# Graph attention on 8 cores: parameter products moved forward, vectors read with step 0, one group of own scores ahead of the second block of transposes, first loads from contiguous memory

### Which function is being tuned?

```python
# x (8192, 128) f32, adj (8192, 8192) int32, W (128, 128), a_vec (256,), b_W (128,), b_a (1,)
h = node_features @ W.T + b_W
a1, a2 = (a_vec[:D_OUT], a_vec[D_OUT:])
e = (h @ a1)[:, None] + (h @ a2)[None, :] + b_a[0]
e = jnp.where(e > 0, e, 0.2 * e)
scores = jnp.where(adjacency_matrix > 0, e, jnp.float32(NEG_INF))
attention = jax.nn.softmax(scores, axis=1)
h_prime = attention @ h
# around it:
x = _layernorm(x + _L0_gnn_ref(x, adj, W, b_W, a_vec, b_a), axis=-1)
```

### What was edited?

- The `repeated` buffer, a copy of three parameter vectors into 128 columns each, is gone. Where TensorE needs a vector in all columns, it reads one column with step 0.
- The products of W with a_vec run on TensorE right behind the arrival of the parameters, ahead of the product that makes the index column for `ident`. The product with b_W runs there too, and ScalarE computes `e0` there instead of behind the second block of turned tiles. W times a1 is kept as one column, not as 128.
- VectorE copies `w2_row` before it makes `ident`.
- `own_scores(0)`, the scores of own tiles 0 and 1, runs before tiles 4 to 7 are turned.
- The first adjacency pair and the first x group are laid out in memory so that each of their halves is one contiguous block; the tiles on the chip are the same. A load of one half still writes 128 partitions.

```diff
-        repeated = sb("repeated", [P, 3, P], F32)
-        w1_col = sb("w1_col", [P, P + 1], F32)
+        w_cols = sb("w_cols", [P, 2], F32)
...
+        def halves(block):
+
+            return block.rearrange("(k q) (h r) -> k (q h) r", k=2, h=2)
...
-                sp.dma_start(x_all[:, lo:hi, :].rearrange("p t d -> p (t d)"),
-                             x_groups[g, :, at * DA:(at + hi - lo) * DA]).then_inc(x_in[r], 16)
+                rows = x_groups[g] if g > 0 else halves(x_groups[0])[at // QUAD]
+                sp.dma_start(x_all[:, lo:hi, :].rearrange("p t d -> p (t d)"), rows).then_inc(x_in[r], 16)
...
-                        sp.dma_start(adj_ring[:, 0, k * R:(k + 1) * R], adj_t[0, :, k * R:(k + 1) * R]).then_inc(first_in[k], 16)
+                        sp.dma_start(adj_ring[:, 0, k * R:(k + 1) * R], halves(adj_t[0])[k]).then_inc(first_in[k], 16)
...
-            act.wait_ge(w_ps, 3)
-            nc.scalar.copy(w1_col[:], psum[:, 5, 0:P + 1]).then_inc(w1_sb, 1)
+            act.wait_ge(w_cols_ps, 1)
+            nc.scalar.copy(w_cols[:], psum[:, 5, 0:2]).then_inc(w_cols_sb, 1)
+            act.wait_ge(e0_ps, 1)
+            nc.scalar.activation(e0[:, 0:1], psum[:, 1, 0:1], ACT.Identity, bias=par[:, COLS + 3:COLS + 4]).then_inc(e0_step, 1)
+            act.wait_ge(e0_step, 1)
+            nc.scalar.activation(e0[:, 1:2], psum[:, 1, 1:2], ACT.Identity, bias=e0[:, 0:1]).then_inc(e0_step, 1)
...
             turned_tiles(1)
-            act.wait_ge(w_ps, 4)
-            nc.scalar.activation(e0[:, 0:1], psum[:, 5, 0:1], ACT.Identity, bias=par[:, COLS + 3:COLS + 4]).then_inc(e0_step, 1)
-            act.wait_ge(e0_step, 1)
-            nc.scalar.activation(e0[:, 1:2], psum[:, 5, 1:2], ACT.Identity, bias=e0[:, 0:1]).then_inc(e0_step, 1)
...
-                nc.tensor.matmul(psum[:, 2 + n // 2, cols], w1_col[:, 0:P], xt_own[:, n * 256:(n + 1) * 256],
+                nc.tensor.matmul(psum[:, 2 + n // 2, cols], w_cols[:, 0:1].to_broadcast([P, P]), xt_own[:, n * 256:(n + 1) * 256],
...
             keep_busy(2)
+            pe.wait_ge(params_in, 16)
+            nc.tensor.matmul(psum[:, 7, 0:D], par_part(COLS + 1, 1).to_broadcast([P, P]), par_part(W_AT), start=True, stop=True).then_inc(w2_ps, 1)
+            nc.tensor.matmul(psum[:, 5, 0:2], par_part(W_AT), par_part(COLS, 2), start=True, stop=True).then_inc(w_cols_ps, 1)
+            nc.tensor.matmul(psum[:, 1, 0:2], par_part(COLS + 2, 1).to_broadcast([P, P]), par_part(COLS, 2), start=True, stop=True).then_inc(e0_ps, 1)
             pe.wait_ge(consts, 3)
             pe.wait_ge(index_step, 8)
             nc.tensor.matmul(psum[:, 6, 16:17], index_row[:], mean_of[:, 0:1], start=True, stop=True).then_inc(index_ps, 1)
             keep_busy(2)
-            pe.wait_ge(params_in, 16)
-            pe.wait_ge(repeats, 1)
-            nc.tensor.matmul(psum[:, 7, 0:D], repeated[:, 1, :], par_part(W_AT), start=True, stop=True).then_inc(w_ps, 1)
-            nc.tensor.matmul(psum[:, 5, 0:P], par_part(W_AT), repeated[:, 0, :], start=True, stop=True).then_inc(w_ps, 1)
-            nc.tensor.matmul(psum[:, 5, P:P + 1], par_part(W_AT), par_part(COLS + 1, 1), start=True, stop=True).then_inc(w_ps, 1)
             pe.wait_ge(ident_made, 1)
             turn_tiles(0)
...
-            turn_tiles(1)
-            pe.wait_ge(w1_sb, 1)
-            nc.tensor.matmul(psum[:, 5, 0:2], repeated[:, 2, :], par_part(COLS, 2), start=True, stop=True).then_inc(w_ps, 1)
+            pe.wait_ge(w_cols_sb, 1)
             for n in range(R // 256):
+                if n == 1:
+                    pe.wait_ge(e0_step, 2)
+                    turn_tiles(1)
                 pe.wait_ge(xt_sb, n // 2 + 1)
                 own_scores(n)
...
-            dve.wait_ge(params_in, 16)
-            nc.vector.tensor_copy(repeated[:], par_part(COLS, 3).rearrange("p (k a) -> p k a", a=1).to_broadcast([P, 3, P])).then_inc(repeats, 1)
+            dve.wait_ge(w2_ps, 1)
+            nc.vector.tensor_copy(w2_row[:], psum[:, 7, 0:D]).then_inc(w2_sb, 1)
             dve.wait_ge(index_ps, 1)
             nc.vector.tensor_copy(index_col[:], psum[:, 6, 16:17]).then_inc(index_sb, 1)
...
-            dve.wait_ge(w_ps, 1)
-            nc.vector.tensor_copy(w2_row[:], psum[:, 7, 0:D]).then_inc(w2_sb, 1)
             dve.wait_ge(w2_sb, 1)
```

More of the change, by code:

```diff
@@ L150, in gat_rows @@
         index_step, index_ps, index_sb, ident_made = sem("index_step"), sem("index_ps"), sem("index_sb"), sem("ident_made")
-        consts, busy_set, repeats = sem("consts"), sem("busy_set"), sem("repeats")
-        w_ps, w2_sb, w1_sb, e0_step, s1_ps, s1_sb, s1_col_ps = (sem(n) for n in (
-            "w_ps", "w2_sb", "w1_sb", "e0_step", "s1_ps", "s1_sb", "s1_col_ps"))
+        consts, busy_set = sem("consts"), sem("busy_set")
+        w2_ps, w_cols_ps, e0_ps, w2_sb, w_cols_sb, e0_step, s1_ps, s1_sb, s1_col_ps = (sem(n) for n in (
+            "w2_ps", "w_cols_ps", "e0_ps", "w2_sb", "w_cols_sb", "e0_step", "s1_ps", "s1_sb", "s1_col_ps"))
         s2_done, first_top, tops_ps, tops_step, tops_done = (sem(n) for n in (
@@ L308, in _ @@
                             sp.wait_ge(far_read, n)
-                        sp.dma_start(adj_ring[:, 0, :], adj_t[n % PAIRS]).then_inc(far_adj, 16)
+                        if n % PAIRS == 0:
+                            sp.dma_start(adj_ring[:, 0, :].rearrange("p (k r) -> p k r", k=2), adj_t[0].rearrange("(k q) (h r) -> (q h) k r", k=2, h=2)).then_inc(far_adj, 16)
+                        else:
+                            sp.dma_start(adj_ring[:, 0, :], adj_t[n % PAIRS]).then_inc(far_adj, 16)
                 for b in range(BLOCKS):
@@ L521, in _ @@
             for b in range(BLOCKS):
-                last = nc.tensor.matmul(psum[:, 6, 2 * b:2 * b + 2], xt_own[:, b * P:(b + 1) * P], w1_col[:, P - 1:P + 1], start=True, stop=True)
+                last = nc.tensor.matmul(psum[:, 6, 2 * b:2 * b + 2], xt_own[:, b * P:(b + 1) * P], w_cols[:], start=True, stop=True)
             last.then_inc(s1_col_ps, 1)
@@ L1054, with halves_in_order @@
     x_groups = x_groups.reshape(groups, P, GROUP * DA)
+    def halves_in_order(block):
+        return block.reshape(P, 2, -1).transpose(1, 0, 2).reshape(P, -1)
     params = _np.ascontiguousarray(_np.concatenate([
@@ L1060 @@
         own = slice(c * rows, (c + 1) * rows)
+        adj_t = _np.ascontiguousarray(_np.roll(adj[own], -c * rows, axis=1).reshape(rows, pairs, PAIR, P).transpose(1, 3, 2, 0)).reshape(pairs, P, PAIR * rows)
+        x_own = _np.roll(x_groups, -c, axis=0)
+        adj_t[0], x_own[0] = halves_in_order(adj_t[0]), halves_in_order(x_own[0])
         in_maps.append({
-            "adj_t": _np.ascontiguousarray(_np.roll(adj[own], -c * rows, axis=1).reshape(rows, pairs, PAIR, P).transpose(1, 3, 2, 0)).reshape(pairs, P, PAIR * rows),
-            "x_groups": _np.roll(x_groups, -c, axis=0),
+            "adj_t": adj_t,
+            "x_groups": x_own,
             "params": params,
```

### Where does the old version spend its time?

How to read it: one execution, slowest core, us unless ns; L and a number is a source line. 1 busy time by engine, 2 the same in 40 slices (tenths; PEclk the granted TensorE clock), 3 DMA queues, 4 the chain that set the end, 5 groups by cost and what they waited for, 6 DMA issues and landing times.

```text
span 149.9 us, 4194 instructions; the slowest of 8 cores (148.4 to 149.9 us)
## 1 busy us (share of the span) xinstructions
PE 136.2 (91%) x1612; PEld 124.4 (83%) x1612; DVE 134.8 (90%) x369; ACT 126.0 (84%) x167; POOL 11.1 (7%) x25
## 2 busy tenths in 40 slices
PE   4997999979998699999999999999999999999720
PEld 1886899978887699899999999999999999999610
DVE  6659799999999999999999999999999896499970
ACT  3377999879987999999997999999999997257740
POOL 2000302002020002000300040030000000000000
PEclk9999599999999999999999999999999999999985
DMA  5899999999999999999999999999999600001111
GB/s 89 132 310 394 318 300 326 327 349 314 349 335 351 348 332 332 329 343 356 292 328 358 345 334 341 332 330 339 312 335 365 232 13 0 4 2 35 35 48 24
DMA packets 7507, 38.76 MB, mean 259 GB/s; under 512 B 832, under 2 KB 2112, under 8 KB 3520
## 3 DMA queue, kind: packets, MB, share of 16 engines
q1 hardware_dynamic: 7488, 38.51, 77.9%
HBM read 37.98 MB, written 0.52 MB: 257 GB/s over the span
## 4 chain that ended last, share of the span: by engine, by line
PE 45%; DVE 20%; issue 3%; ACT 1%; DVEq 0%; ACTq 0%
PE psum L533 23%; PE psum L531 22%; DVE masks L740 2%; DVE edge L735 2%; DVE high L853 2%; DVE masks L745 2%; DVE scrap L654 2%; DVE y L874 2%; DVE num L860 2%; DVE prod L680 2%; DVE stats L879 1%; DVE parts L703 1%; DVE mv L889 1%; DVE rden L865 1%; DVE mv L884 0%
## 5 line engine op out<-in xcount | busy, mean ns | idle before, releaser
L531 PE MATMUL psum<-parts,masks 128*128 128x258 f16 x512 | 119.8, 275 | 4.2 <-DVE masks L745 3.3
L533 PE MATMUL psum<-parts,masks 128*128 128x129 f16 x1024 | 119.9, 223 | 0.0
L533 PEld LDWEIGHTS psum<-parts,masks 128*128 128x128 fp8e4 x1024 | 100.6, 98 | 7.2
L358 ACT ACTIVATE sign<-s_row,s_neg 128x1024 int8<-128x1024 f32 x63 | 68.6, 1137 | 0.0
L531 PEld LDWEIGHTS psum<-parts,masks 128*128 128x128 fp8e4 x512 | 50.8, 99 | 6.0 <-DVE masks L745 3.6
L376 ACT ACTIVATE edge<-adj_ring 128x1024 int8<-128x1024 int32 x25 | 26.1, 1044 | 1.5 <-DMA adj_ring<-adj_t 1.5
L740 DVE SCALAR_TENSOR_TENSOR masks<-edge,sign 128x512 uint32<-128x512 uint32 (+1 forms) x33 | 22.4, 678 | 2.8 <-ACT edge L376 2.3
L735 DVE TENSOR_SCALAR edge<-adj_ring 128x1024 uint8<-128x1024 int32 (+1 forms) x31 | 24.7, 795 | 0.0
L745 DVE SCALAR_TENSOR_TENSOR masks<-edge,masks 128x512 uint32<-128x512 uint32 (+1 forms) x33 | 22.3, 675 | 0.3
L680 DVE TENSOR_TENSOR prod<-x_all,vk 128x1032 f32<-128x1032 f32 (+1 forms) x17 | 19.8, 1169 | 0.1
L703 DVE SCALAR_TENSOR_TENSOR parts<-prod,parts 128x1032 f16<-128x1032 f32 (+1 forms) x17 | 19.8, 1166 | 0.0
(11 more groups left out here) (87 smaller groups left out, 68.6 us busy)
## 6 DMA issues: line engine op xcount, KB each, us to landing
adj_ring<-adj_t SPq DMA_DIRECT2D x31, 1024.0 KB, 24.6
x_all<-x_groups SPq DMA_DIRECT2D x7, 516.0 KB, 25.9
adj_ring<-adj_t SPq DMA_DIRECT2D x2, 512.0 KB, 8.8
x_all<-x_groups SPq DMA_DIRECT2D x2, 258.0 KB, 4.5
out<-o SPq DMA_DIRECT2D x8, 64.0 KB, 1.6
par<-params SPq DMA_DIRECT2D x1, 128.0 KB, 23.2
par<-params SPq DMA_DIRECT2D x1, 66.0 KB, 2.0
```

The lines of the kernel that those rows point to most:

```text
L358: nc.scalar.activation(sign[:, p % SIGN_RING, k * R:(k + 1) * R], s1_row[:], ACT.Sign, bias=s2_neg[:, t:t + 1], scale=-1.0).then_inc(sign_ ...
L531: nc.tensor.matmul(acc_pos(b), mask(0), part(0, 0, PARTS), start=(t == 0), stop=(t == TILES - 1), skip_group_check=True)
L533: last = nc.tensor.matmul(acc_neg(b), mask(1), part(1, lo, lo + DA), start=False, stop=(t == TILES - 1 and lo > 0), skip_group_check=True)
```

### What were the times without the change?

| what | us |
|---|---|
| median of 3 runs (lowest, highest) | 152.26 (151.91, 152.4) |
| the profiled execution | 151.72 |
| its span, slowest core | 149.9 |
| spans of the 8 cores | 148.4 to 149.9 |
| busy in the span: TensorE, VectorE, ScalarE | 136.2, 134.8, 126.0 |

### What happened to the run time?

Run time stayed within half a per cent, up by 0.3%.

The changed kernel took 152.43 us (median of 20 runs, 151.85 to 152.8) against 152.04 us before (20 runs, 151.25 to 152.59): ratio 1.003, 95% interval 1.0018 to 1.0043. It is slower by about 0.4 us. The profiled execution's slowest core spans 150.8 us (before 149.9); over the 8 cores the span is 149.5 us on the mean (before 149.1). Three runs of the experiments (154.23, 155.52 and 166.4 us) were in a slow state, over 1.5% above the fastest of their kernel, and are left out of the ratios and the mean spans.

The account below looks back on a forecast made before the run. Up to about 61 us TensorE waits for VectorE's masks; the early path runs through own scores, s1_row and ScalarE's edge. Only first transposes 0.1 us earlier counted, carried to the end: 152.1 us, range 151.3 to 152.8.

Parts of the forecast that it names:

- same: Whole kernel: the case that its time stays the same, chance 0.45, beside faster 0.35 and slower 0.20.
- the handover from ScalarE's edge to pair 1's mask: Start of pair 1 on VectorE: the mask follows the end of ScalarE's edge as before, 0.14 us behind it.
- A shift at the start reaches the end almost whole: From VectorE's early work to the kernel's end: about 0.1 us gained at the start is carried to the end.
- The own scores come out even: Own scores on TensorE, ahead of s1_row: they end at 11.98 us against 11.92, so the order alone gives nothing.
- The first transposes come 0.1 us earlier: First transposes on TensorE: 0.1 us earlier, as W products start some 1.2 us sooner but index product and ident lose about as much.
- Faster first loads bring nothing: First adjacency half, before pair 1's masks: VectorE has 0.70 us of slack, so faster loads alone gain nothing.
- Reading with step 0 is free: TensorE's reads of one column in place of a repeated copy: taken to cost nothing.

### Why was the prediction wrong?

The prediction was 152.1 us, about 0.1 us less than the 152.26 us known of the kernel before, with "same" as the likeliest case. The kernel came out 0.4 us slower (152.43 against 152.04 us).

**The main cause, and the step that failed.** The main cause, as far as the traces of the result show, is a pause of 0.49 us in VectorE's queue in front of pair 1's mask, where there were 0.05 us before. In that pair of traces the mask starts 0.50 us later (mean of 8 cores, 16.70 to 17.20 us), and the span grows by nearly as much (149.08 to 149.54 us); what follows the mask takes the same time, 132.4 us before and 132.3 after. On the slowest cores the whole shift of the mask is this one gap: ScalarE's edge of pair 1 ends at 16.89 us as before (16.92), VectorE's wait for it ends as before, and then the mask starts 0.49 us later in place of 0.05. (Their spans grow by 0.85 us, 149.92 to 150.77, so in these two executions another 0.45 us lies behind the mask.) On the mean of the cores the 0.50 us are 0.44 us of the gap and 0.24 us of a later edge on ScalarE, less 0.18 us that two cores had in hand before: there the mask started 0.94 and 0.52 us later than ScalarE's edge would have let it (16.46 and 16.01 us against 1.18 us behind the start of the edge at 14.34 and 14.31), and (0.94 + 0.52) / 8 is 0.18.

The step of the prediction that failed is the handover from ScalarE's edge to pair 1's mask. It took the mask to follow the edge as before, 0.14 us behind its end, although the change takes an instruction out of VectorE's stream ahead of it: a term put at nothing, without a reason. It measured 0.57 us.

The gap hangs on the place in VectorE's instruction stream and on nothing else that was tried. With the mask as recorded instruction 59 it was 0.49 to 0.50 us on all 8 cores of six traces: the changed kernel three times, with the old memory layout, with the old order of transposes, and the old kernel with only one VectorE instruction taken out. With the mask as number 60 or 63 it was 0.04 to 0.05 us on all 8 cores of five traces, among them the changed kernel with a single empty instruction added far ahead. In the kernel with four empty instructions added, number 59 is another mask, and on the three cores where a wait stands straight ahead of it, it starts 0.49 us behind that wait, 0.38 us of it covered by the mask that runs meanwhile. In the old kernel number 59 is the wait for ScalarE's edge itself. That the pause is hidden in it there is inferred from this.

**A shift at the start reaches the end almost whole: right in the measured pair, too strong elsewhere.** The prediction had VectorE's early work set the end. In the measured pair 0.50 us at the mask were 0.46 us in the span. On another chip the changed kernel was 0.7 us late at that mask and still took 0.9974 of the old one's time (0.9954 to 0.9994), and VectorE's edges waited 0.54 us for the adjacency from 45 to 75 us in the old kernel there, against 0.1 us in the measured pair. So the worth of the gap in time is not shown by an experiment: with one empty instruction put in, which takes the gap away, the kernel took 153.27 us and without it 153.33 on a third chip; with four put in 153.22 and without them 153.10 on the second. On the chip of the result no kernel without the gap was timed but the old one. That the gap makes up the loss rests on the accounting of the two traces of the result.

**The own scores come out even: right for the slowest cores only.** The prediction summed 7.1 + 0.94 + 1.12 + 2.82 = 11.98 us for the end of the own scores against 11.92. The second half of s1_row then started at 12.00 us against 12.02. But it took 0.94 us a group for every core. In the old kernel two cores of eight run the groups in 0.43 us from start to start, and there ScalarE's edge starts at 14.3 us; with the changed order no core of that trace has it before 15.2. These two cores (later by 1.49 and 1.05 us) make the edge later on the mean, by 0.24 us; on the other six it starts 0.10 us earlier. With the order alone put back the edge came 1.0 us earlier on the mean of the cores (15.10 against 16.10 to 16.16 us), but in that trace TensorE stepped up to the higher rate by 10.9 us on 6 of 8 cores, and how much of this the order does is not shown. Two things go with the new order: ScalarE's second copy of turned tiles, ahead of its other work, comes 1.4 us later, and TensorE waits for the first copy (0.34 to 0.48 us) where it had work before. This is the second part of the shift on the mean of the cores. The two cores were not the slowest, so it bears little on the measured time. The prediction did not see it because it costed TensorE's row alone and not ScalarE's.

**The first transposes come 0.1 us earlier: right on the slowest core, nothing on the mean.** They started at 5.24 us on the slowest core (before 5.35), but at 5.93 on the next slowest, and at 5.41 on the mean of the cores both before and after. The index product now waits for the parameters, and as a rule the transposes start 2.53 us after the first product with W. On another chip, where the parameters let that product start only at 4.17 us, they started at 6.71 us.

**Faster first loads bring nothing: right for pair 1's mask, open for what follows.** From 2 to 12 us the loads moved 259 GB/s in place of 242, VectorE's first edge came at 9.38 in place of 10.23 us, and pair 1's mask was no earlier for it. With the old layout alone put back, on another chip, it was 232 against 248 GB/s, with a first edge at 10.46 against 9.74 us. On chips where VectorE waits for the adjacency later on, such a head start may pay. The mean span of the changed kernel was 0.33 and 0.30 us below that of the old one on two chips, and 0.13 us below with the old layout put back, each ± 0.08 to 0.12; that the loads are why it was not slower there is argued, not shown.

**Reading with step 0 is free: nothing against it.** On the slowest core the product with the broadcast vector started at 2.71 us right as the parameters had landed, and own scores from the broadcast column ran 0.43 us from start to start, as before.

### What carries over to other kernels?

When a wait stands on the path, compare the end of its releaser with the start of what it released, before and after: a changed distance (0.14 to 0.57 us here) is neither of the two engines' work. Taking an instruction out of a queue moves all that follows to another place in the stream, so an effect of 0.3% at one place should be tried with one empty instruction put in ahead of it, before the change itself is judged. And when work is put in front on one engine, follow the next engine's program order: what it now gets later may stand ahead of all else that it has to do.

### What did the runs show of the hardware that was not expected?

- A pause of 0.49 us in VectorE's queue at one place of the program, right behind a wait that ended, whatever the data and the loads did; with the same instruction one place further it was 0.05 us. It was seen in the traces of the result and of the three other chips, and no other instruction that VectorE starts right behind a wait, with nothing else running, comes more than 0.11 us after it. The traces record the packets that load instructions: none starts from the beginning of the span to 18.3 us on any core, so the pause is not the time of such a packet. But the first one of queue 14 starts 3.5 to 5.1 us behind pair 1's mask in the six traces with the pause in front of it (mean 4.1) and 1.6 to 3.8 us behind it in the five others (mean 2.4). That hints at a link to the loading of instructions and doesn't show one. The Trainium skill, "Runtime: NRT & Kernel Launch", section "Instruction fetch mechanics", says that an engine's program is streamed in blocks of 256 instructions, and that crossing a boundary is mostly hidden. The traces bear out "mostly" if this place is such a boundary, but that it is one, no run here shows.
- The passes of the own scores (128x256, f32) have two rates. In the kernel before, core 1 starts one every 0.43 us and core 0 one every 0.215 us, while the granted clock in the rows reads 1.00 in both. The clock records of these cores begin only at 12.0 us (core 1) and 6.9 us (core 0), so the 1.00 ahead of that is no measurement. Where the rate changes among these passes it steps up once, from 0.43 to 0.215 us, between 7.6 and 12.7 us, and the clock records begin there; with the transposes put in front again it stepped up by 10.9 us on 6 of 8 cores, in the changed kernel of the result not before 10.2 us on any. Over all traces the records begin before 9.9 us on 10 of 32 cores with the transposes in front, on none of 56 with the new order, in which TensorE waits 0.34 to 0.48 us for ScalarE's first copy. By the Trainium skill, "TensorE: Matmul & The Clock Gate", part 1, the engine starts at 1.2 GHz and goes to 2.4 GHz once it has been busy; the factor of two between the passes agrees with that.
- Contiguous halves moved 16 GB/s more between 2 and 12 us than strided ones (248 against 232, one trace each), although each partition gets the same bytes.
- The same program differs by chip: 152.04 us on the chip of the result, 153.5 to 153.6 us on the three others, and which of two kernels that differ by 0.3% is ahead differed with it.
